# An attention and feed-forward kernel: one addition of a fold runs ahead of placing the token integers

## What was changed

In the iterations of tiles 2 to 14, the second addition of head 0's fold (L1101) runs directly behind the first (L1099), and `place_tokens` (L1174) behind both; before, it stood between the two. `fold` loses its argument that chose one of its additions. POOL's order (`multiply_c` first half, `bias_factors`, `multiply_c` second half, `sum_head` of both heads) is the same before and after.

```diff
@@ -1089,16 +1089,14 @@
                                 view(q_ext[p], q_at + HALF * B, [[2 * EXT, 2], [0, HALF], [1, CH8]]),
                                 ALU.mult).then_inc(z_ready, 1)
 
-            def fold(j, p, head, reuse, parts=range(2)):
-                t = 2 * j + p
+            def fold(j, p, head, reuse):
+                t = 2 * j + p
+                dve.wait_ge(z_ready, LB * t + 2 * head + 2)
+                if reuse:
+                    dve.wait_ge(attn_ready, 2 * t + head - 1)
                 second, first = fold_rows(head)
-                if 0 in parts:
-                    dve.wait_ge(z_ready, LB * t + 2 * head + 2)
-                    if reuse:
-                        dve.wait_ge(attn_ready, 2 * t + head - 1)
-                    v.tensor_tensor(*second, ALU.add)
-                if 1 in parts:
-                    v.tensor_tensor(*first, ALU.add).then_inc(folded_ready, 1)
+                v.tensor_tensor(*second, ALU.add)
+                v.tensor_tensor(*first, ALU.add).then_inc(folded_ready, 1)
 
             def residual(j, p, reuse):
                 t = 2 * j + p
@@ -1373,10 +1371,8 @@
                 scale_tokens(*one)
                 multiply_q(*now, 0, 1)
                 if prepare:
-                    fold(*now, 0, True, range(0, 1))
+                    fold(*now, 0, True)
                 place_tokens(*one, True)
-                if prepare:
-                    fold(*now, 0, True, range(1, 2))
                 multiply_q(*now, 1, 0)
                 multiply_q(*now, 1, 1)
                 fold(*now, 1, True)
```

## What the kernel has to compute

```python
x = x + xattn(ctx, ctx, layernorm(x), ssm_kernel, D, 8)
x = x + ffn(layernorm(x), w1, b1, w2, b2)

def xattn(k, v, q, ssm_kernel, D, head_dim):
    kv = einsum('bhil,bhjl->bijhl', k_, v_)          # k_, v_, q_: heads of 8 channels
    y = causal convolution of kv with ssm_kernel along l (length 512)
    out = y + kv * D
    return einsum('bijhl,bhil->bjhl', out, q_)       # then back to (B, H * head_dim, L)

def bit_linear(x, w, b, dim):                        # ffn: bit_linear, gelu, bit_linear
    x_q = round(x_norm * 127 / max|x_norm|) / scale  # x_norm: RMS norm of x
    return x_q @ (sign(w) * mean|w|).T + b
```

## Where the time went without the edit

| | |
|---|---|
| time, median of 3 runs | 379.05 us (378.85 to 379.07) |
| time of the profiled execution | 378.88 us |
| its span | 377.1 us |
| PE busy | 332.4 us (88%) |
| VectorE (DVE) busy | 322.7 us (86%) |
| ScalarE (ACT) busy | 245.4 us (65%) |
| GpSimd (POOL) busy | 241.5 us (64%) |
| chain that ended last, by engine | POOL 35%, PE 30%, issue 14%, DVE 11%, ACT 4%, DMA 4% |
| its largest lines | PE L497 20%, POOL L920 11%, POOL L942 10%, POOL L950 5% |
| idle of POOL just before L942, released by DVE L1101 | 43.0 us in 60 |
| mean granted TensorE clock | 0.973 of full speed |

### One profiled run, no edit

The page is one execution under the profiler, slowest core; times in us unless marked ns, Lnnn a source line. Parts: engine busy times, 40 slices in busy tenths (PEclk is TensorE's granted clock), DMA queues, the critical chain, the costliest instruction groups (busy, mean ns, idle before and its releaser), DMA issues.

```text
span 377.1 us, 6324 instructions
## 1 busy us (share of the span) xinstructions
PE 332.4 (88%) x1633; PEld 214.3 (57%) x1650; DVE 322.7 (86%) x731; ACT 245.4 (65%) x433; POOL 241.5 (64%) x332
## 2 busy tenths in 40 slices
PE   1785865989999999999999999999999999999694
PEld 0564653655747474756566565747474756565242
DVE  4599757698999999899999999999999999988872
ACT  3874952595858677684848484858677684837261
POOL 6602635497868677677768686868677777757220
PEclk9997868999999999999999999999999999999989
DMA  6959671045443526272726253443527271313012
GB/s 176 328 182 280 226 226 56 7 94 103 113 105 88 137 60 165 56 167 56 164 56 130 67 121 80 104 112 91 132 56 167 56 167 56 57 28 57 2 28 56
DMA packets 47587, 41.57 MB, mean 110 GB/s; under 512 B 32009, under 2 KB 32009, under 8 KB 47570
## 3 DMA queue, kind: packets, MB, share of 16 engines
q1 hardware_dynamic: 47570, 41.37, 43.1%
HBM read 29.73 MB, written 4.29 MB: 90 GB/s over the span
## 4 chain that ended last, share of the span: by engine, by line
POOL 35%; PE 30%; issue 14%; DVE 11%; ACT 4%; DMA 4%; POOLq 1%; SPq 0%; DVEq 0%; ACTq 0%
PE ps_y L497 20%; POOL prod L920 11%; POOL folded_head L942 10%; POOL attn_t L950 5%; POOL factors L977 3%; POOL folded_head L946 3%; PE ps_t L508 2%; PE ps_t L468 2%; PE ps_f L700 2%; DVE z L1087 2%; POOL per_unit L979 2%; PE ps_f L546 2%; DMA gq_t<-in_L_ffn_w 1%; DVE z L1081 1%; DMA g<-in_L_ffn_w 1%
## 5 line engine op out<-in xcount | busy, mean ns | idle before, releaser
L497 PE MATMUL ps_y<-prod,band 128*128 128x288 f32 x640 | 170.7, 418 | 1.1 <-DVE z L1087 1.1
L497 PEld LDWEIGHTS ps_y<-prod,band 128*128 128x128 f32 x640 | 120.5, 195 | 32.4 <-issue 2.4
L920 POOL TENSOR_TENSOR prod<-c_ext 128x1024 f32<-128x1024 f32 x31 | 73.1, 2362 | 10.4 <-ACT c_ext L722 10.4
L942 POOL TENSOR_TENSOR folded_head<-folded_head 128x352 f32<-128x352 f32 (+1 forms) x60 | 49.1, 841 | 43.0 <-DVE folded_head L1101 43.0
L546 PE MATMUL ps_f<-w1s,xq_t 128*128 128x512 bf16 x225 | 59.2, 383 | 0.9 <-issue 0.2
L756 ACT ACTIVATE cent<-x,neg_mean 128x512 f32<-128x512 f32 x15 | 10.8, 721 | 65.0 <-DVE neg_mean L1126 65.0
L562 PE MATMUL ps_f<-w2s,gq_t 128*128 128x512 bf16 x224 | 50.8, 379 | 0.0
L781 ACT ACTIVATE g<-ps_f,unit 128x512 f32<-128x512 f32 x60 | 41.0, 683 | 9.9 <-PE ps_f L550 8.7
L1101 DVE TENSOR_TENSOR folded_head<-z 128x512 f32<-128x512 f32 x31 | 46.4, 1496 | 0.0
L1087 DVE TENSOR_TENSOR z<-ps_y,q_ext 128x512 f32<-128x512 f32 x64 | 43.5, 679 | 0.0
L1181 DVE TENSOR_REDUCE gmaxs<-g 128x1 f32<-128x512 f32 x60 | 37.2, 672 | 4.1 <-ACT g L781 4.1
(11 more groups left out here) (138 smaller groups left out, 470.4 us busy)
## 6 DMA issues: line engine op xcount, KB each, us to landing
band<-kern_reversed SPq DMA_DIRECT2D x32, 256.0 KB, 3.6
c_in<-in_ctx SPq DMA_DIRECT2D x16, 256.0 KB, 3.6
x_in<-in_x SPq DMA_DIRECT2D x16, 256.0 KB, 3.6
g<-in_L_ffn_w SPq DMA_DIRECT2D x8, 512.0 KB, 5.6
x_res<-in_x SPq DMA_DIRECT2D x16, 256.0 KB, 3.5
out<-y_out SPq DMA_DIRECT2D x16, 256.0 KB, 2.9
y_out<-in_L_ffn_w SPq DMA_DIRECT2D x4, 512.0 KB, 5.4
gq_t<-in_L_ffn_w SPq DMA_DIRECT2D x4, 512.0 KB, 5.8
```

Source lines behind the costliest of these rows:

```text
L497: last = nc.tensor.matmul(ps_y[lb][:, SKIP:NPR], band[p][:, head, at:at + P], prod[p][:, mb, head, SKIP:], start=(mb == 0), stop=(mb == lb))
L920: pe_.tensor_tensor(*products_of(p, half), ALU.mult).then_inc(prod_ready[half], 1)
L942: pe_.tensor_tensor(into, into, other, ALU.add).then_inc(sum_step, 1)
```

## On the chip

Faster: a run takes 2.9% less time than it did.

The changed kernel takes 367.81 us (366.91 to 369.04 in 4 runs) beside 378.95 us (378.63 to 379.07) of the kernel before: a ratio of 0.971, 95% interval 0.967 to 0.975, faster by 11 us.

A forecast was written before the change was run, and what follows sets the result against it. The prediction took the chain from POOL's second product through both heads' sums to TensorE's transposes as the bound. 13 times 0.15 to 0.2 us, 2 us or a little more off 379.05, gave 377.0 us, 8 in 10 between 373.4 and 380.0.

The forecast's parts named there:

- The path and its limit: POOL's chain to TensorE's transposes bounds the stretch; TensorE's 0.81 us idle before them caps the gain at some 10 us.
- Head 0's part called a wash: Head 0's addition avoids 0.63 us behind POOL's product but holds factor operations about 0.6 us; sums still start near 204.8.
- Head 1's folds estimated at 0.2 us: Head 1's folds take turns between POOL's additions; only start-up time overlaps, saving an estimated 0.2 us per iteration.
- The two together: Head 0's wash plus head 1's start-up overlap: 0.15 to 0.2 us saved in each of 13 iterations.
- Freeing VectorE about 2.2 us sooner: VectorE is free about 2.2 us sooner, so head 1's folds are asked for near 205.4, inside POOL's sums.
- Placing the integers: Moves from 201.62 to about 202.0, beside the product's start, undisturbed before, while TensorE is still convolving.
- The way to a slower time: Several factor operations wait in turn, 0.3 us net lost per iteration, nothing gained at head 1: 383 us; slower by over 0.2%: 0.23.

## Review

### Why the prediction was wrong

The prediction was 377.0 us, in a range of 373.4 to 380.0; the time is 367.81 us. Its direction and its mechanism held; the size of two terms didn't.

- *The path and its limit: right.* It said that POOL's chain, from its second product over the sums of both heads to TensorE's transposes of them, sets the period, and that TensorE's 0.81 us of idle time before the transposes, some 10 us over 13 iterations, is about all there is to gain. The main cause of the gain is that this chain ends about 0.8 us sooner in 12 of these iterations, so that TensorE's wait goes: its period fell from 20.16 to 19.35 us, and the 13 iterations took 10.1 us less at the same granted clock (1.00 of full speed, the upper level). With the order of the kernel before and one of POOL's additions left out for each head (0.8 us off that chain) the kernel also fell by 3.0%. In the changed kernel the same omission brought only 1.4 us more, for TensorE was busy in 251.0 of the 252.6 us of these iterations already.
- *Head 0's part called a wash: wrong, the step that failed first.* It set 0.63 us saved behind the product against 0.6 us lost among the factor operations, as if nearly the whole length of the addition (0.68 us) were added to POOL's order. The moved addition held only one factor operation, 0.52 us instead of 0.19: a loss of 0.33 us. The addition had started 0.21 us before that operation did, and the operation ended 0.05 us behind it (197.15 after 197.10), so that most of its own 0.19 us lay under the addition too. With head 1's work held back until POOL's product had ended, so that this part alone was left, the kernel took 375.55 us, a gain of 1.0% and not zero.
- *Head 1's folds estimated at 0.2 us: the second size that failed, less than half of what was measured.* They now run between POOL's sums of head 0 and lengthen those by 0.97 us (2.27 instead of 1.62 us, and 0.71 instead of 0.39), where POOL had idled 1.43 us for them: 0.46 us saved. The kernel with head 1's work held back agrees: letting it go saved another 0.51 us in an iteration. The prediction took the folds and the sums to be strictly one after the other, less one start-up; more than that overlaps.
- *The two together: 0.8 us, not 0.15 to 0.2 us.* 0.63 less 0.33, and 0.46, are 0.76 us; the trace shows 0.8. Since the limit was put at 0.81 us, the change nearly reached the best case of the prediction's own argument, which its range left out.
- *Freeing VectorE about 2.2 us sooner: right, but worth something only together with sums that start on time.* VectorE goes on to head 1 1.75 us behind the start of the fold's first addition, where it was 4.27 us: 2.5 us sooner. With the second addition moved behind VectorE's products for head 1, VectorE was as free and head 1's folds ran between the sums, but POOL waited 1.11 us behind its product: 381.91 us, no gain (0.5% slower; in its trace most of that lies outside the changed iterations).
- *Placing the integers: right.* It starts straight behind the fold, takes 0.41 us beside 0.42, and TensorE was still convolving.
- *The way to a slower time*, several factor operations each held in turn for more than the 0.63 us saved, did not come about: in the shown iteration one of them was held 0.33 us more than before, and the last one not at all (0.20 us). In each of the 13 iterations only one of them took 0.52 us or so because of the second addition.

### What to carry to other kernels

When two engines take turns, don't add the whole length of a moved instruction to the other engine's order: read from the trace what a held instruction shows beyond its own undisturbed time (here 0.33 us for an addition of 0.68 us), since part of the one that waits lies under the one that runs. Here a VectorE addition that can't run beside a long POOL instruction did better ahead of it, among POOL's small dependent ones, than just behind its start or behind VectorE's next products. Where the wait before the busiest engine is known (0.81 us in an iteration here), it is about the best case of any change to the chain that feeds it, and the range should reach it if the terms can add up to it.

### What the runs showed of the hardware that was not expected

Folds and POOL's operations exclude each other, but less than fully in time. The same second addition took 2.70 us when it was issued 0.21 us behind the start of POOL's product, and 0.68 us when it came first; in the first case it ended only 0.55 us behind the product. The factor operation of 0.19 us that the addition held ended 0.05 us behind it. Two POOL additions, together 1.62 us when undisturbed, took 2.27 us while a fold of 0.89 us ran in turn with them: 0.65 us more and not 0.89. VectorE's products that read one input from PSUM weren't touched: the one that starts at 197.36 us takes 0.55 us while POOL's product runs, and that product keeps its 2.37 us.

The Trainium skill, "SBUF — State Buffer", section "Who interferes with whom", says that a VectorE instruction with two inputs in SBUF contends with a GpSimd instruction that reads SBUF, that the port pair the two engines share is an exclusive lock, for which the order of issue decides who blocks, and that one with at most one SBUF input, outside certain modes, does not contend. The traces agree in who is held (the addition, 2.70 us instead of 0.68) and who isn't (the product out of PSUM, 0.55 us); by that rule alone one would add whole lengths, and for these shapes the 0.65 us measured for a fold of 0.89 us is what to take instead.
